# Gate and up weights of 16 experts kept in SBUF and read raw in float32 by register

## The diff under test

GU holds the gate and up parts of all 16 experts, in one tensor; Pb, PT, XN, XNT, w1q and w1o become views of it. Each part is loaded once the stage that used its place has ended. TensorE reads the tile's expert number into a register itself and multiplies raw float32 rows by raw float32 weights: four matmuls of 256 columns per tile in place of twelve passes. The rows are no longer split, and their copies go to SXf. Rows, down weights and the two late shared units get buffers of their own; the late units' weights lie where the last tiles' rows were and are split by ScalarE and GpSimd after them.

```diff
+        GU = sb("GU", [P, EXPERTS, W_GU])
+        Pb = part_of_gu(0, 4).rearrange("p (v a n) -> p v a n", v=2, a=4)
...
+        SXf = [zeros[:, :], Vbd[:, :, :, :, :].rearrange("p u b a n -> p (u b a n)")]
+        slot_rows_in = CTX[:, RAW:2 * RAW, :]
+        late_gu = [CTX[:, RAW + 2 * c:RAW + 2 * c + 2, :].rearrange("p a n -> p (a n)") for c in range(2)]
...
-        def raw_gu(r):
-            return raw[r][:, D:D + W_GU]
+        def raw_gu(engine, base, s):
+            if s >= SLOT_TILES:
+                return late_gu[s - SLOT_TILES]
+            e = engine.value_load(tile_expert[0:1, ds(counter(base)(s), 1)], min_val=0, max_val=EXPERTS - 1)
+            return GU[:, ds(e, 1), :].rearrange("p o n -> p (o n)")
...
-        LAPS = (SLOT_TILES - HEAD) // RAW
+        LAPS = (SLOT_TILES - HEAD) // RAW - 1
...
+            sp.wait_ge(c_wl, 1)
+            load_gu(14, 16)
+            sp.wait_ge(c_qps, PAIRS)
+            load_gu(12, 14)
+            sp.wait_ge(c_pt, UNITS * PAIRS)
+            load_gu(0, 4)
+            sp.wait_ge(c_pv, UNITS * PAIRS)
+            load_gu(4, 8)
+            sp.wait_ge(g_l, PAIRS)
+            sp.wait_ge(g_cp, PAIRS)
+            sp.wait_ge(g_lps, PAIRS)
+            load_gu(8, 12)
...
-                if s >= RAW:
-                    sp.wait_ge(r_wlg, n(s - RAW + 1))
-                sp.dma_start(raw_gu(r), w[:, 0:W_GU]).then_inc(ld_gu[r], 16)
+                    sp.wait_ge(r_xt, s - 1)
+                    c = s - SLOT_TILES
+                    sp.dma_start(late_gu[c], w[:, 0:W_GU]).then_inc(ld_late[c], 16)
...
-            with gp.Fori(0, WEIGHTS // RAW) as i:
-                for s in range(RAW):
-                    split_gu(i, s)
+            for c in range(LATE):
+                v = (SLOT_TILES + c) % 2
+                gp.wait_ge(r_whg, c + 1)
+                gp.tensor_tensor(Wl[:, v, 0:W_GU], late_gu[c], Wh[:, v, 0:W_GU].bitcast(F32),
                                  op=ALU.subtract).then_inc(r_wlg, 1)
+            gp.wait_ge(r_wlg, LATE)
...
-                if s + 2 < WEIGHTS:
-                    gu_high(base, s + 2)
+                if s == SLOT_TILES or s == SLOT_TILES + 1:
+                    late_high(s - SLOT_TILES)
...
-                if s + 1 < SLOT_TILES:
-                    slots_low(base, s + 1)
...
-                    pe.wait_ge(r_wlg, n(s + 1))
-                    pe.wait_ge(r_xl, n(s + 1))
+                    w_gu = raw_gu(pe, base, s)
+                    pe.wait_ge(r_xh, n(s + 1))
...
                     for h in range(HC):
-                        w = slice(h * 2 * INTER, (h + 1) * 2 * INTER)
-                        last = three(bank(v)[:, 0:2 * INTER], SXh[:, v, h, :], SXl[:, v, h, :], Wh[:, v, w], Wl[:, v, w],
-                                     h == 0, h == HC - 1)
+                        last = pe.matmul(bank(v)[:, 0:2 * INTER], SXf[v][:, h * P:(h + 1) * P], w_gu[:, h * 2 * INTER:(h + 1) * 2 * INTER],
+                                         start=(h == 0), stop=(h == HC - 1))
...
             turn_slots(None, 0)
+            pe.wait_ge(ld_gu, 16 * EXPERTS)
+            pe.wait_ge(g_chain, WEIGHED + ROUTE_STEPS)
             run_slots(pe, slot_step)
```

More of the change, by code:

```diff
@@ L81, in build, with part_of_gu @@
         br = sb("br", [P, LORAS])
-        w1q = sb("w1q", [P, HC, HEADS_PER_GROUP, P])
+        GU = sb("GU", [P, EXPERTS, W_GU])
+        def part_of_gu(first, count_):
+            return GU[:, first:first + count_, :].rearrange("p e n -> p (e n)")
+        Pb = part_of_gu(0, 4).rearrange("p (v a n) -> p v a n", v=2, a=4)
+        PT = part_of_gu(4, 4).rearrange("p (v a n) -> p v a n", v=2, a=4)
+        XN = part_of_gu(8, 2).rearrange("p (u n) -> p u n", u=4)
+        XNT = part_of_gu(10, 2).rearrange("p (u h t) -> p u h t", u=4, h=HC)
+        w1q = part_of_gu(12, 2).rearrange("p (h a n) -> p h a n", h=HC, a=HEADS_PER_GROUP)
+        w1o = part_of_gu(14, 2).rearrange("p (a n) -> p a n", a=HEADS_PER_GROUP)
         w1k = sb("w1k", [P, HC, P])
         w1v = sb("w1v", [P, HC, P])
-        w1o = sb("w1o", [P, HEADS_PER_GROUP, D])
         gate_t = sb("gate_t", [P, HC, EXPERTS])
@@ L91, in build @@
         rstd = sb("rstd", [P, PAIRS])
-        XN = sb("XN", [P, 4, D])
-        XNT = sb("XNT", [P, 4, HC, P])
         XNTh = sb("XNTh", [P, PAIRS, HC, P], F32R)
@@ L101, in build @@
         Vs = sb("Vs", [P, 2, 4, P])
-        Pb = sb("Pb", [P, 2, 4, D])
-        PT = sb("PT", [P, 2, 4, D])
         Osb = sb("Osb", [P, 2, 4, P])
@@ L174, in build @@
         RAW = 4
-        raw = [big[:, v].rearrange("p a n -> p (a n)") for big in (Pb, PT) for v in range(2)]
+        SXf = [zeros[:, :], Vbd[:, :, :, :, :].rearrange("p u b a n -> p (u b a n)")]
+        slot_rows_in = CTX[:, RAW:2 * RAW, :]
+        late_gu = [CTX[:, RAW + 2 * c:RAW + 2 * c + 2, :].rearrange("p a n -> p (a n)") for c in range(2)]
+        raw_down = [lora_in[:, :, :].rearrange("p h n -> p (h n)")[:, 0:D], lora_out[:, :],
+                    w1k[:, :, :].rearrange("p h n -> p (h n)"), w1v[:, :, :].rearrange("p h n -> p (h n)")]
         Yst = CTX[:, 0:RAW, :]
@@ L213, in build @@
         ld_w = [sem(f"ld_w{v}") for v in range(2)]
-        ld_slots, ld_gu, ld_dn, st_y = [[sem(f"{n}{v}") for v in range(RAW)] for n in ("ld_slots", "ld_gu", "ld_dn", "st_y")]
+        ld_slots, ld_dn, st_y = [[sem(f"{n}{v}") for v in range(RAW)] for n in ("ld_slots", "ld_dn", "st_y")]
+        ld_gu = sem("ld_gu")
+        ld_late = [sem(f"ld_late{c}") for c in range(2)]
         xs_filled, dispatched = sem("xs_filled"), sem("dispatched")
@@ L252, in build @@
         SLOT_STEP, ROUTE_STEPS = 14, 18
-        def raw_gu(r):
-            return raw[r][:, D:D + W_GU]
+        def raw_gu(engine, base, s):
[3 more added lines that the diff above has]
+            return GU[:, ds(e, 1), :].rearrange("p o n -> p (o n)")
         def raw_dn(r):
-            return raw[r][:, D + W_GU:]
+            return raw_down[r]
         def slot_rows(list_, k):
@@ L343, in _, with load_gu @@
                 sp.dma_start(xs_fill[:, r], zeros[:, :].unsqueeze(1).broadcast_to([P, FILL, D])).then_inc(xs_filled, 16)
+            def load_gu(first, last):
+                for e in range(first, last):
+                    sp.dma_start(GU[:, e, :], io["w_all"][e][:, 0:W_GU]).then_inc(ld_gu, 16)
+            sp.wait_ge(c_wl, 1)
[10 more added lines that the diff above has]
+            load_gu(8, 12)
             sp.wait_ge(g_chain, WEIGHED + ROUTE_STEPS)
@@ L363, in fetch @@
                         sp.wait_ge(dispatched, 16 * TOP_K * PAIRS)
-                    sp.dma_start(raw[r][:, 0:D], slot_rows(io["xs"], n(s))).then_inc(ld_slots[r], 16)
+                    sp.dma_start(slot_rows_in[:, r, :], slot_rows(io["xs"], n(s))).then_inc(ld_slots[r], 16)
                 if s >= RAW:
@@ L510, in _ @@
                                           None).then_inc(dispatched, 16)
[L513 to L516, removed]
+            for c in range(LATE):
+                v = (SLOT_TILES + c) % 2
+                gp.wait_ge(r_whg, c + 1)
+                gp.tensor_tensor(Wl[:, v, 0:W_GU], late_gu[c], Wh[:, v, 0:W_GU].bitcast(F32),
                                  op=ALU.subtract).then_inc(r_wlg, 1)
-            with gp.Fori(0, WEIGHTS // RAW) as i:
-                for s in range(RAW):
-                    split_gu(i, s)
-            for s in range(WEIGHTS // RAW * RAW, WEIGHTS):
-                split_gu(None, s)
+            gp.wait_ge(r_wlg, LATE)
             for r in range(RAW):
@@ L705, in act_high, with late_high @@
                 act.activation(Ah2[:, (q + k) % 2, :], A22, ACT.Copy).then_inc(d_ah, 1)
[L707 to L714, removed]
+            def late_high(c):
+                act.wait_ge(ld_late[c], 16)
+                act.wait_ge(d_u, SHARED_UNITS)
+                act.activation(Wh[:, (SLOT_TILES + c) % 2, 0:W_GU], late_gu[c], ACT.Copy).then_inc(r_whg, 1)
             def slots_high(base, s):
                 act.wait_ge(r_xt, counter(base)(s + 1))
-                act.activation(SXh[:, s % 2].rearrange("p h t -> p (h t)"), bank(4 + s % 2), ACT.Copy).then_inc(r_xh, 1)
+                if s >= 2:
+                    act.wait_ge(r_gu, counter(base)(s - 1))
+                act.activation(SXf[s % 2], bank(4 + s % 2), ACT.Copy).then_inc(r_xh, 1)
             def store(base, s):
@@ L745, in slot_step @@
                     act.activation(TH[:, v, :], bank(v)[:, 0:INTER], ACT.Tanh, scale=0.5).then_inc(r_th, 1)
-                if s + 2 < WEIGHTS:
-                    gu_high(base, s + 2)
+                if s == SLOT_TILES or s == SLOT_TILES + 1:
+                    late_high(s - SLOT_TILES)
             for q in range(SHARED_UNITS):
                 tanh_of(0, q)
-                if q == 3:
-                    gu_high(None, 0)
                 act_high(0, q)
-            gu_high(None, 1)
             slots_high(None, 0)
@@ L1142, in _ @@
```

(8 more changed lines are left out.)

## What the kernel has to compute

```python
x = x + xattn0(layernorm(x), ctx);  x = x + lora_ffn(layernorm(x))
x = x + xattn1(layernorm(x), ctx, mask)            # x: 1024 rows of 512
x = x + moe(layernorm(x))

def moe(x2):                                       # 16 experts, inner width 128, top 2
    g_s, u_s = split(x2 @ shared_w_gate_up.T)      # shared expert, inner width 512
    shared = silu(g_s) * u_s @ shared_w_down.T
    combine = top2_weights(softmax(x2 @ gate_w.T))
    g, u = split(einsum('th,eih->eti', x2, w_gate_up))
    out_e = einsum('eti,ehi->eth', silu(g) * u, w_down)
    return einsum('eth,te->th', out_e, combine) + shared
```

## Where the time went without the edit

| what | value |
|---|---|
| time, median of 3 (lowest to highest) | 566.26 us (565.19 to 566.5) |
| the profiled execution: time, span | 566.99 us, 565.1 us |
| busy PE, PEld, DVE | 475.7, 374.4, 381.0 us |
| busy ACT, POOL | 253.5, 256.2 us |
| mean granted TensorE clock | 0.954 |
| DMA share, 440 to 480 us of the span | 0.98, at 359 GB/s |

### Its profile

How to read it: one execution, slowest core, us unless ns; L and a number is a source line. 1 busy time by engine, 2 the same in 40 slices (tenths; PEclk the granted TensorE clock), 3 DMA queues, 4 the chain that set the end, 5 groups by cost and what they waited for, 6 DMA issues and landing times.

```text
span 565.1 us, 10667 instructions
## 1 busy us (share of the span) xinstructions
PE 475.7 (84%) x3494; PEld 374.4 (66%) x3494; DVE 381.0 (67%) x777; ACT 253.5 (45%) x538; POOL 256.2 (45%) x227
## 2 busy tenths in 40 slices
PE   0688999999878689999999967999688888888993
PEld 0456766666645578888888647778566666666872
DVE  4667777677587357977778846764377777777367
ACT  0456665565633155443444413312266676665210
POOL 3365464645560461133321204337376666666460
PEclk9799999999999899999999976699799999999997
DMA  5930000004940000000000000025889999995373
GB/s 174 342 127 2 2 0 0 1 2 164 406 175 0 0 1 2 2 0 0 0 0 0 1 0 2 0 89 222 289 307 376 361 363 355 363 354 196 108 219 139
DMA packets 32078, 72.64 MB, mean 129 GB/s; under 512 B 4913, under 2 KB 5425, under 8 KB 31665
## 3 DMA queue, kind: packets, MB, share of 16 engines
q1 hardware_dynamic: 23984, 55.64, 26.9%
q0 software_dynamic: 2560, 8.39, 4.5%
q10 hardware_dynamic: 5504, 8.23, 3.9%
HBM read 49.44 MB, written 22.81 MB: 128 GB/s over the span
## 4 chain that ended last, share of the span: by engine, by line
PE 42%; issue 19%; DVE 16%; POOL 10%; ACT 8%; DMA 3%; SPq 1%; DVEq 0%; ACTq 0%; POOLq 0%
PE banks L1219 6%; PE banks L1394 5%; PE banks L1221 5%; PE banks L1220 5%; POOL PT L442 4%; DVE Wh L1160 3%; ACT SXh L718 3%; PE banks L1429 3%; POOL Pb L440 3%; POOL xs L509 3%; PE banks L1415 2%; PE banks L1564 2%; DVE Vs L1181 2%; DMA X<-in_x 2%; DVE Vs L1177 2%
## 5 line engine op out<-in xcount | busy, mean ns | idle before, releaser
L440 POOL TENSOR_TENSOR Pb<-Pb,rsums 128x512 f32<-128x512 f32 x32 | 34.9, 1090 | 57.4 <-DVE rsums L846 57.4
L1219 PE MATMUL banks<-Wh,SXh 128*128 128x256 f32 (+1 forms) x156 | 51.7, 332 | 6.7 <-DVE SXl L1099 6.1
L516 POOL TENSOR_TENSOR Wl<-Pb,Wh 128x1024 fp32r<-128x1024 f32 x17 | 40.6, 2390 | 25.0 <-ACT Wh L714 25.0
L479 POOL TENSOR_TENSOR XNTh<-KTh,block_mask 128x512 fp32r<-128x512 f32 x16 | 16.7, 1045 | 76.7 <-DVE KTl L953 76.7
L841 DVE TENSOR_REDUCE neg_max<-banks 128x1 f32<-128x512 f32 x64 | 41.0, 684 | 13.9 <-PE banks L1257 13.9
L1220 PE MATMUL banks<-Wl,SXh 128*128 128x256 f32 (+1 forms) x156 | 48.7, 312 | 0.0
L1221 PE MATMUL banks<-Wh,SXl 128*128 128x256 f32 (+1 forms) x156 | 48.5, 311 | 0.0
L516 POOL TENSOR_TENSOR Wl<-PT,Wh 128x1024 fp32r<-128x1024 f32 x16 | 38.6, 2412 | 20.8 <-ACT Wh L714 20.8
L648 ACT ACTIVATE PT<-banks 128x512 f32<-128x512 f32 x32 | 19.1, 598 | 55.2 <-PE banks L1415 55.2
L564 ACT ACTIVATE Pb<-banks,neg_max 128x512 f32<-128x512 f32 x32 | 22.0, 689 | 41.2 <-DVE neg_max L841 41.2
L1219 PEld LDWEIGHTS banks<-Wh,SXh 128*128 128x128 f32 x156 | 30.5, 196 | 11.2 <-DVE SXl L1099 7.0
(11 more groups left out here) (217 smaller groups left out, 1364.5 us busy)
## 6 DMA issues: line engine op xcount, KB each, us to landing
Pb<-in_w_all SPq DMA_DIRECT2D x17, 512.0 KB, 5.5
xs<-zeros SPq DMA_DIRECT2D x8, 1024.0 KB, 13.9
PT<-in_w_all SPq DMA_DIRECT2D x16, 512.0 KB, 5.5
ys<-CTX ACTq DMA_DIRECT2D x31, 256.0 KB, 5.2
Pb<-in_w_all SPq DMA_DIRECT2D x17, 256.0 KB, 4.2
Pb<-xs SPq DMA_DIRECT2D x16, 256.0 KB, 5.5
PT<-in_w_all SPq DMA_DIRECT2D x16, 256.0 KB, 4.4
PT<-xs SPq DMA_DIRECT2D x15, 256.0 KB, 5.6
```

The costliest lines, as they stand in the source:

```text
L440: gp.tensor_tensor(p_rows(n, 0), p_rows(n, 0), rsums[:, 2 * n:2 * n + 1].broadcast_to([P, D]), op=ALU.mult).then_inc(a_norm, 1)
L516: gp.tensor_tensor(Wl[:, v, 0:W_GU], raw_gu(s % RAW), Wh[:, v, 0:W_GU].bitcast(F32), op=ALU.subtract).then_inc(r_wlg, 1)
L1219: pe.matmul(out, lhs_h, rhs_h, start=first, stop=False)
```

## On the chip

Run time went up by 3.9%.

The changed kernel takes 587.59 us, the median of 4 runs (586.77 to 589.29), against 566.24 us before. The two medians give a ratio of 1.0377; the ratio on record, over the runs and not the medians, is 1.0386, 95% interval 1.0365 to 1.0407. The profiled execution took 587.14 us, its span is 585.4 us.

The account below looks back on a forecast made before the run. The prediction took a ring through ScalarE and VectorE to bound the loop, with TensorE taking over after the change. From 566 us, +3 for the steps, −4 for the start and +6 for the tail gave 571 us, range 552 to 588.

Parts of the forecast that it names:

- The ring: Loop over routed tiles: the bound through transpose of A2, ScalarE, VectorE and two products passes to TensorE; no separate size.
- The step: Loop over 31 routed tiles: a step goes from 3.50 to 3.65 us, about +0.1 us, 30 times: +3 us.
- The cover: In each loop step: down product and next tile's transposes cover 1.1 us of hand-overs; set at 1.15 us.
- The tail: Behind the loop: two shared gate_up products each wait 4 us for ScalarE copy and GpSimd split, partly hidden: +6 us.
- The start: Ahead of tile 0: the 4.32 us weight load and its copy go, −4 us.
- The way to the other side: In the loop: register load costs TensorE almost nothing, steps fall to 3.2 us, 558 us in all; chance of faster 0.33.

## Review

### Why the direction was right and the size was not

The time was forecast at 571 us, 552 to 588, with 0.60 on slower. Measured were 587.59 us: slower, inside the range at its upper edge, and a loss of 21 us where 5 were forecast. Two terms of the sum failed, the step of the loop and the tail behind it.

**The main cause.** Two waits made the kernel slower than its gains could pay for, and neither is the float32 arithmetic. First, TensorE reads the tile's expert number into a register between the transpose of the activations and the float32 matmuls, in its own order, with nothing left to run: 0.84 us a step, 25 us in 30 steps. With that load taken away (fixed weight places, so other weights) the kernel took 564.25 us with steps of 3.17 us; with the load only moved to the start of the step it took 567.03 us with steps of 3.29 us; the change has 4.01 us, the kernel before 3.63. Second, the late shared units' weights are split behind the loop and TensorE waits for it: with the split moved into the loop alone the kernel took 576.97 us, and the tail fell from 59.0 us to the 46.2 us of the kernel before. With both moves it took 556.09 us, less than the 565.78 us of the kernel before.

**The ring: right.** The forecast said that the old ring through VectorE (transpose of A2, ScalarE, VectorE's splits and casts, the two products) would give way and TensorE's own order would set the step. Within the step after, every interval is TensorE's, and with the register load moved to the start of the step TensorE is busy 94.6 of 95 us of the loop.

**The step: forecast +0.1 us, measured +0.38; this step of the sum failed.** It was put together as 1.8 us for the float32 matmuls, 1.15 us for the down product and row transposes that cover the other engines' hand-overs, 0.1 us for the transpose of A2 and 0.6 us for the register load, 3.65 in all. Measured by starts, in one step: 1.64, then 0.89 + 0.48 = 1.37, then 1.06 for transpose and load together.
- The register load was mis-sized: 0.6 us were set for it, 0.84 us are exposed on TensorE, which makes the sum 3.89. The 0.6 came from a 0.9 us interval on SyncE's queue, and there it fits: the load's own records fill 0.61 us (446.32 to 446.93 in the trace of the kernel before). On TensorE they fill 0.68 us (441.87 to 442.55). What was left out is the 0.36 us from the last of them to the first matmul at 442.91; the address arithmetic for that matmul stands there, at 442.81.
- The cover was mis-sized. From the start of the first down pass to that of the second it is 0.42 us and not 0.23, which adds 0.2 us; the traces show it in every step behind float32 matmuls (0.41 to 0.43), also with fixed weight places and no register load (442.31 to 442.74), and in none behind the twelve passes before (0.23 to 0.24). The down product then takes 0.89 us.
- The float32 matmuls were a little cheaper than forecast, 1.64 us against 1.8. The Trainium skill, "FP8 and Floating Point Precision", section "TensorE Precision Notes", states that true FP32 takes four passes through the array. The trace agrees roughly: 0.41 us for a float32 matmul of 256 columns, where one of the twelve passes before came every 0.115 us, a factor of 3.6.
- The starting point was one step of 3.50 us; the steps alternate, and the mean of all 30 is 3.63. From 3.50 the forecast's own 3.65 is +0.15 us, so 30 steps give 4.5 us and not the 3 that went into the sum.

Float32 is therefore not free on TensorE. The gate and up product and the first down pass take 1.64 + 0.42 us after and took 1.47 + 0.23 us before, start to start, 0.36 us more a step. It is only cheaper than the ring it replaces: steps of 3.17 us with fixed weight places and no register load, against 3.63.

**The tail: forecast +6 us, measured +12.8; this step failed too.** The wait itself was foreseen: two stalls of 4 us, each for a ScalarE copy queued behind the last tiles' work and a GpSimd split. Measured are 4.84 us from the last transpose to the first unit's first pass, where before it was 0.08, and 4.44 us from the last down pass to the second unit's first pass, where before it was 0.23: 4.76 and 4.21 us more, 1 us above forecast. Two things were wrong around the stalls. The sum took 2 us off because the gathers would hide a part; nothing was hidden. And the clock after a stall was put at nothing. The windows after, over the first stall, the passes behind it, the second stall and the passes behind that (the granted clock is the third number from the end):

```profile
526.70:531.20 4.50, 0.04 (x1) 0.00 (x0) 1.32 (x3) 1.82 (x3) 2.34 (x1) 0.97 0.31 117
531.20:534.20 3.00, 2.96 (x7) 2.40 (x8) 0.00 (x0) 0.00 (x0) 0.00 (x0) 0.50 0.00 0
534.20:538.90 4.70, 4.70 (x21) 3.67 (x20) 0.00 (x0) 0.00 (x0) 0.00 (x0) 0.99 0.01 3
538.90:543.10 4.20, 0.19 (x1) 0.00 (x0) 2.50 (x4) 2.49 (x4) 2.35 (x1) 0.77 0.17 62
543.10:547.90 4.80, 4.75 (x11) 3.79 (x12) 0.69 (x1) 0.17 (x1) 3.62 (x4) 0.50 0.36 96
547.90:552.00 4.10, 4.10 (x19) 3.31 (x19) 1.38 (x2) 0.66 (x2) 3.19 (x4) 0.99 0.71 209
```

After the stalls TensorE runs 3 and 4.8 us at 0.50, the 1.2 GHz level. The 24 passes of a shared gate and up product take 7.0 and 7.8 us, start to start (531.25 to 538.25 and 543.15 to 550.96), where before they took 5.6 and 5.4. The ends after, then both before:

```profile
538.25 0.39 PE L1233 MATMUL banks<-Wh,Ah 128*128 128x512 f32 x1
...
550.96 0.40 PE L1233 MATMUL banks<-Wh,SXh 128*128 128x512 f32 x1
```

```profile
518.96 0.48 PE L1219 MATMUL banks<-XNTh,Wh 128*128 128x512 f32 x1
...
524.53 0.39 PE L1219 MATMUL banks<-Wh,Ah 128*128 128x512 f32 x1
...
525.22 0.39 PE L1219 MATMUL banks<-XNTh,Wh 128*128 128x512 f32 x1
...
530.65 0.40 PE L1219 MATMUL banks<-Wh,SXh 128*128 128x512 f32 x1
```

That is 3.8 us, and 4.76 + 4.21 + 3.8 is the whole 12.8. The Trainium skill, "TensorE: Matmul & The Clock Gate", section "What's actually happening", says that the throttled clock is the default and that activity releases it. These two stalls agree: the passes behind each start at 0.50 and go on at 0.99.

**The start: forecast −4 us, measured −3.8, for another reason than forecast.** The weight load ahead of tile 0 did leave the chain, but the first down weights followed it there, and from the end of the scatter of the row copies to the first transpose only 1.0 us was won (12.3 us before, 11.3 after). The other 2.8 us lie far ahead of the loop, in the router's logits, whose 32 records took 6.85 us before and 4.00 after. Before:

```profile
343.60:347.40 3.80, 3.80 (x21) 3.80 (x19) 2.69 (x4) 2.68 (x6) 3.80 (x4) 0.50 0.02 6
```

After:

```profile
343.60:347.40 3.80, 3.80 (x33) 3.76 (x31) 2.81 (x6) 2.74 (x6) 3.33 (x4) 0.89 0.03 6
```

The same matmuls ran at another granted clock, the third number from the end. With the register load early, with the late split early and with both moves, whose code there is that of the change, the clock in this window was 0.50 again, and the first transpose came 1.6, 2.8 and 2.2 us earlier than before, not 3.8; with fixed weight places it was 0.86. So this part goes with the execution and not with the change, and the agreement of −4 with −3.8 is luck.

**The way to the other side** was a register load that costs nothing, steps of 3.2 us and 558 us in all. Such a step was right, 3.17 us with fixed weight places and no load, but the time was 564.25 us, as the tail was undersized there as well (60.1 us). The gain of 0.35 us a step in that sum does not fit its own numbers either: from 3.50 to 3.2 it is 0.30.

### What to carry to other kernels

A change that takes work off several engines is priced on the one engine that gains a duty: lay its instructions in order and ask at each what else could run there. A register load belongs behind matmuls that are already queued, not between a transpose and the matmuls that need the register. When weights move to a new place, follow the last users of the old pipeline too: a split that had run ahead of the matmuls for 31 tiles came too late for the last two units, and 10.6 us came back when it was moved into the loop. And a stall on TensorE is priced with the slower clock behind it: here two stalls of 9 us together brought another 3.8.

### What the runs showed of the hardware that was not expected

- A register load on TensorE, with its addressing, costs 0.84 us a step where it stands between the transpose and the matmuls that need it, and 0.12 us at the start of the step, where matmuls are queued ahead of it. There its records lie at 438.67 to 439.35, while the float32 matmuls of the tile before still run and before the down product that precedes it in the program has started (439.60). The Trainium skill, "Advanced Engine Details and Errata", section "Sequencer Loop", says that the sequencer pushes engine instructions into a queue, where they wait for semaphores, and starts a control instruction in microcode; these times agree, if a register load is such an instruction.
- The pauses of 0.5 to 0.8 us in every step left the clock alone: it is 1.00 over the whole loop after. After the stalls of 4.8 and 4.4 us it was 0.50.
- In the router's logits TensorE's records fill 3.80 of 3.80 us at a granted clock of 0.50 before, and as much at 0.89 after; the code there is the same but for the place of the operand.
- While GpSimd split the late weights inside the loop, VectorE's cast of the down weights took 2.07 to 2.10 us and not 0.42, and ended 0.3 us after the split. What holds the cast no run took apart.
- Behind float32 matmuls the second 512-column pass starts 0.42 us after the first, the others follow at 0.23. What it waits for no run took apart.
